# Two buffers of dispatched rows, a later place of the group scatters, and waits by expert in the block loop

**Profile.** One profiled execution on the slowest core, in us unless ns is written; L12 is line 12 of the kernel. 1 busy time (PEld: TensorE's weight loads), 2 busy tenths in 40 slices (PEclk: granted clock), 3 DMA queues, 4 the chain that ended last, 5 costly groups with the idle time before them and its releaser, 6 DMA issues.

```text
span 482.4 us, 6381 instructions
## 1 busy us (share of the span) xinstructions
PE 340.8 (71%) x1788; PEld 272.0 (56%) x1789; DVE 281.2 (58%) x883; ACT 124.1 (26%) x254; POOL 121.9 (25%) x145
## 2 busy tenths in 40 slices
PE   0969696839894796975647450846489988888870
PEld 0757463628683674754535350533189977777750
DVE  3077558777797857878848762035036555554540
ACT  1012117400680104911028200110033432323200
POOL 7020022011302083110540126003303333233232
PEclk9987595958995598975759656575889999999986
DMA  8799941000790020031100002001223333433322
GB/s 278 273 332 335 336 144 47 1 1 1 320 422 31 2 46 6 2 113 38 29 23 0 4 24 52 0 12 29 49 56 60 63 55 56 66 48 62 44 24 31
DMA packets 29266, 42.38 MB, mean 88 GB/s; under 512 B 5965, under 2 KB 26490, under 8 KB 28602
## 3 DMA queue, kind: packets, MB, share of 16 engines
q1 hardware_dynamic: 20038, 33.84, 21.2%
q0 software_dynamic: 7968, 5.92, 8.8%
q10 hardware_dynamic: 1236, 2.33, 1.4%
HBM read 22.17 MB, written 19.86 MB: 87 GB/s over the span
## 4 chain that ended last, share of the span: by engine, by line
PE 31%; DVE 25%; DMA 24%; issue 8%; POOL 7%; ACT 2%; POOLq 1%; ACTq 0%; SPq 0%; DVEq 0%
DMA out_rows<-front,yrow 20%; POOL dispatched L471 6%; PE psA L548 5%; PE psA L584 5%; DVE vmax L1167 4%; PE psB L699 2%; DMA dispatched<-xs,slotu 2%; PE psB L707 2%; DMA mw<-in_posr 2%; PE psB L731 2%; PE psB L537 2%; PE psB L653 1%; DVE v L1177 1%; DVE lnst L1007 1%; PE psB L631 1%
## 5 line engine op out<-in xcount | busy, mean ns | idle before, releaser
L486 POOL DMA_INDIRECT out_rows<-front,yrow x26 | 40.8, 1570 | 94.8 <-DMA out_rows<-front,yrow 69.9
L784 PE MATMUL psA<-mw,hpad 128*128 x208 | 52.7, 398 | 13.4 <-DVE hpad L1336 13.3
L775 PEld LDWEIGHTS psB<-xT,v 128*128 128x128 f32 x416 | 51.6, 196 | 2.8 <-ACT xT L953 1.6
L775 PE MATMUL psB<-xT,v 128*128 128x128 f32 x416 | 52.1, 280 | 0.9 <-ACT xT L953 0.9
L784 PEld LDWEIGHTS psA<-mw,hpad 128*128 128x128 f32 x208 | 38.4, 194 | 22.1 <-issue 17.6
L471 POOL DMA_INDIRECT dispatched<-xs,slotu x24 | 33.0, 1377 | 51.2 <-DVE slotu L1282 45.1
L548 PE MATMUL psA<-tokw,front 128*111 128x256 f32 (+1 forms) x144 | 33.9, 397 | 11.8 <-DMA mw<-in_posr 11.8
L548 PEld LDWEIGHTS psA<-tokw,front 128*111 128x111 f32 (+1 forms) x144 | 25.2, 176 | 19.3 <-issue 11.4
L1336 DVE TENSOR_SCALAR hpad<-psB,mb 128x128 f32<-128x128 f32 x104 | 29.3, 344 | 5.5 <-PE psB L775 4.6
L949 ACT ACTIVATE v<-mw 128x1024 f32 x26 | 27.5, 1057 | 18.3 <-issue 18.3
L423 POOL TENSOR_SCALAR lnv<-lnmv 111x3 f32<-111x3 f32 x16 | 3.8, 239 | 110.5 <-DVE lnmv L1010 110.4
(11 more groups left out here) (230 smaller groups left out, 677.7 us busy)
## 6 DMA issues: line engine op xcount, KB each, us to landing
dispatched<-padrow SPq DMA_DIRECT2D x5, 2470.0 KB, 21.4
mw<-in_mw SPq DMA_DIRECT2D x2, 4096.0 KB, 18.2
front<-in_pat SPq DMA_DIRECT2D x4, 888.0 KB, 5.0
front<-dispatched SPq DMA_DIRECT2D x26, 130.0 KB, 2.1
mw<-in_w1f SPq DMA_DIRECT2D x1, 1024.0 KB, 9.3
mw<-in_w2f SPq DMA_DIRECT2D x1, 1024.0 KB, 10.5
front<-in_mb SPq DMA_DIRECT2D x1, 1024.0 KB, 5.5
out_rows<-hall SPq DMA_DIRECT2D x4, 222.0 KB
```

The costliest lines, as they stand in the source:

```text
L486: p.indirect_dma_start(out=out, out_offset=bass.IndirectOffsetOnAxis(ap=yrow[:, q:q + 1], axis=0), in_=yb[:, j, :], in_offset=None, comput ...
L775: ins = mm(psB[:, j, f * 128:(f + 1) * 128], w1s[:, j, c, f * 128:(f + 1) * 128], xbT[:, j, c, :], start=(c == 0), stop=(c == DC - 1))
L784: ins = mm(psA[:, 2 + j, 0:D], hTe[:, j, f, :], mw2[:, bass.ds(e, 1), f, :], start=(f == 0), stop=(f == FFC - 1))
```

**Starting point.**

| | before |
|---|---|
| time, median of 3 runs (lowest to highest) | 484.61 us (483.04 to 484.62) |
| the profiled execution: its time, its span | 484.19 us, 482.4 us |
| busy TensorE matmul, VectorE, GpSimd | 340.8, 281.2, 121.9 us |
| chain that ended last, by engine: PE, DVE, DMA, issue, POOL | 31%, 25%, 24%, 8%, 7% |
| of it: output scatters (out_rows<-front,yrow) | 20% |
| of it: GpSimd's group scatters (L471) | 6% |
| GpSimd's group scatters L471: number, mean of one | 24, 1377 ns |
| GpSimd's loop scatters L486: number, mean of one | 26, 1570 ns |
| GpSimd's add L423, mean of one; a power L425 in the chain | 239 ns; 0.89 us |

**Task.**

```python
xf = layernorm(h).reshape(-1, 256)              # 1184 tokens
logits = xf @ Wr + br                           # 8 experts
topk_w, topk_idx = top_k(logits, 2)
gate = sum(one_hot(topk_idx, 8) * softmax(topk_w)[..., None], axis=1)
hid = relu(einsum('th,ehf->etf', xf, W1) + b1[:, None, :])    # 256 -> 512
y = einsum('etf,efh->eth', hid, W2) + b2[:, None, :]          # 512 -> 256
out = h + einsum('te,eth->th', gate, y)
```

**Patch.**

`xs` and the scatters' indices `slotu` exist twice, by the group's parity, each with its own semaphore; c_ln3 waits for the scatters of two groups back. In ORDER the two scatter steps move from behind a_out to behind a_ln. In the loop GpSimd reads from a table, for every block, how many stores of each `yb` buffer belong to blocks of preceding experts, and waits for these alone. Six more steps on VectorE compute the table; each idle block gets padding rows of its own behind the output, so that 26*128 rows are cleared there instead of 128.

```diff
 ORDER = ("... b_f2b:2 s_l1:1 a_out:1 "
-         "c_slot:3 a_tok:0 c_slot2:3 a_tok2:0 s_bias:0 b_ln2:1 c_st3:2 b_norm2:1 c_ln3:2 s_fuse:0 b_q:1 "
-         "a_ln:0 c_cols3:2 b_f1a:1 ...
+         "a_tok:0 a_tok2:0 s_bias:0 b_ln2:1 c_st3:2 b_norm2:1 c_ln3:2 s_fuse:0 b_q:1 "
+         "a_ln:0 c_slot:3 c_slot2:3 c_cols3:2 b_f1a:1 ...
-        xs = sb("xs", [PT, NT, DW])
+        xs2 = [sb(f"xs{n}", [PT, NT, DW]) for n in range(2)]
-        slotu = sb("slotu", [PT, 2, NT], U32)
+        slotu = [sb(f"slotu{n}", [PT, 2, NT], U32) for n in range(2)]
...
-            sp.dma_start(out[B * S:, :], padrow[:, 0:D]).then_inc(residual, 16)
+            sp.dma_start(out[B * S:, :].rearrange("(n p) d -> p n d", p=128),
+                         padrow[:, 0:D].unsqueeze(1).to_broadcast([128, NBLK, D])).then_inc(residual, 16)
...
+            pool.wait_ge(turns, TURNS)
             def store(b, q):
                 j = q % 2
+                landed = [pool.value_load(bturn[0:1, n, b:b + 1], min_val=16, max_val=16 * (NBLK // 2))
+                          for n in range(min(b, 2))]
                 need(pool, "ys", b)
                 need(pool, "yrows", b)
-                if b:
-                    pool.wait_ge(y_stored[1 - j], ((b - 1) // 2 + 1) * 16)
+                for n in range(min(b, 2)):
+                    pool.wait_ge(y_stored[n], landed[n])
                 p.indirect_dma_start(out=out, ... compute_op=ALU.add).then_inc(y_stored[j], 16)
...
             def c_ln3(g):
-                if g:
-                    dve.wait_ge(dispatched, 16 * 2 * NT * g)
-                normalise(g, lambda i: row(g, i), xs[:, :, 0:D], 2, "rstd3", "xn3")
+                if g > 1:
+                    dve.wait_ge(dispatched[g % 2], 16 * 2 * NT * (g // 2))
+                normalise(g, lambda i: row(g, i), xs2[g % 2][:, :, 0:D], 2, "rstd3", "xn3")
...
+            d.tensor_tensor(bw[:, 3], bw[:, 2], blkno[:], ALU.mult)
+            turn_step(d.tensor_tensor(bw[:, 4], bw[:, 2], nblk[:, 3, :].unsqueeze(1).to_broadcast([128, NBLK, E]), ALU.mult))
+            turn_step(d.tensor_reduce(bres[:, 2:4], bw[:, 3:5], AX, ALU.add))
+            d.scalar_tensor_tensor(yoff[:], bres[:, 2, :], -128.0, own[:], ALU.mult, ALU.add)
+            turn_step(d.tensor_scalar(turn[:, 1], bres[0:1, 3], 0.5, -0.25, ALU.mult, ALU.add))
+            turn_step(d.tensor_scalar(turn[:, 1], turn[:, 1], MAGIC, -MAGIC, ALU.add, ALU.add))
+            turn_step(d.tensor_tensor(turn[:, 0], bres[0:1, 3], turn[:, 1], ALU.subtract))
+            turn_step(d.tensor_scalar(bturn[:], turn[:, 0:2], 16.0, 16.0, ALU.mult, ALU.max))
...
-                d.tensor_copy(yrow[:, q:q + 1], xb[:, q, D:D + 1])
+                d.tensor_scalar(yrow[:, q:q + 1], xb[:, q, D:D + 1], yoff[:, bass.ds(b, 1)], None, ALU.add)
```

More of the change, by code:

```diff
@@ L57 @@
 ORDER = ("b_spread:2 b_round:2 c_cols4:3 c_rt:3 a_pv:1 c_rank:3 a_pv2:1 b_f2:2 b_f2b:2 s_l1:1 a_out:1 "
-         "c_slot:3 a_tok:0 c_slot2:3 a_tok2:0 s_bias:0 b_ln2:1 c_st3:2 b_norm2:1 c_ln3:2 s_fuse:0 b_q:1 "
-         "a_ln:0 c_cols3:2 b_f1a:1 a_norm:0 c_yv:2 a_cols:0 s_tern:0 b_f1b:1 c_v:2 b_f1c:1 a_proj:0 "
+         "a_tok:0 a_tok2:0 s_bias:0 b_ln2:1 c_st3:2 b_norm2:1 c_ln3:2 s_fuse:0 b_q:1 "
+         "a_ln:0 c_slot:3 c_slot2:3 c_cols3:2 b_f1a:1 a_norm:0 c_yv:2 a_cols:0 s_tern:0 b_f1b:1 c_v:2 b_f1c:1 a_proj:0 "
          "b_f1d:1 c_sc:2 a_proj2:0 a_prod:0 b_amax:1 c_pv:2 a_soft:0 c_ln4:2 ").split()
@@ L209, in vit_tower @@
         idle = sb("idle", [128, NBLK])
+        own = sb("own", [128, NBLK])
+        yoff = sb("yoff", [128, NBLK])
+        turn = sb("turn", [1, 2, NBLK])
+        bturn = sb("bturn", [1, 2, NBLK], I32)
         blkno = sb("blkno", [128, NBLK, E])
         eno = sb("eno", [128, NBLK, E])
-        bw = yc[:].rearrange("p j t -> p (j t)")[:, 0:3 * NBLK * E].rearrange("p (j b e) -> p j b e", b=NBLK, e=E)
-        bres = sb("bres", [128, 2, NBLK])
+        bw = yc[:].rearrange("p j t -> p (j t)")[:, 0:5 * NBLK * E].rearrange("p (j b e) -> p j b e", b=NBLK, e=E)
+        bres = sb("bres", [128, 4, NBLK])
         gate2 = sb("gate2", [128, XBUF, 2])
@@ L244, in vit_tower @@
         sg = {k: Signal(sem(k), n) for k, n in (per | per_block).items()}
-        dispatched, pads, plan = (sem(n) for n in ("dispatched", "pads", "plan"))
+        pads, plan, turns = (sem(n) for n in ("pads", "plan", "turns"))
+        dispatched = [sem(f"dispatched{n}") for n in range(2)]
         x_loaded = [sem(f"x_loaded{n}") for n in range(XBUF)]
@@ L283, in vit_tower @@
         PLAN = 10
+        TURNS = 6
         TERNARY = 6
@@ L345, in _ @@
             sp.wait_ge(plan, PLAN)
-            sp.wait_ge(dispatched, 16 * 2 * G * NT)
+            for j in range(2):
+                sp.wait_ge(dispatched[j], 16 * 2 * NT * (G // 2))
             need(sp, "lg_mm", G - 1)
@@ L380, in _ @@
             p.iota(idle[:], pattern=[[128, NBLK]], base=DUMMY - 128 * LEAST, channel_multiplier=0, allow_small_or_imprecise_dtypes=True)
+            p.iota(own[:], pattern=[[128, NBLK]], base=0, channel_multiplier=0, allow_small_or_imprecise_dtypes=True)
             p.iota(eno[:], pattern=[[0, NBLK], [1, E]], base=0, channel_multiplier=0, allow_small_or_imprecise_dtypes=True)
@@ L462, in c_slot, with dispatch @@
                     pool.wait_ge(pads, 16 * PADS)
-                dispatch(0)
+                dispatch(g, 0)
             def c_slot2(g):
-                dispatch(1)
-            def dispatch(k):
+                dispatch(g, 1)
+            def dispatch(g, k):
                 for i in range(NT):
                     n = ROWS[i]
-                    p.indirect_dma_start(out=disp, out_offset=bass.IndirectOffsetOnAxis(ap=slotu[0:n, k, i:i + 1], axis=0),
-                                         in_=xs[0:n, i, :], in_offset=None).then_inc(dispatched, 16)
+                    p.indirect_dma_start(out=disp, out_offset=bass.IndirectOffsetOnAxis(ap=slotu[g % 2][0:n, k, i:i + 1], axis=0),
+                                         in_=xs2[g % 2][0:n, i, :], in_offset=None).then_inc(dispatched[g % 2], 16)
             in_order(a_ln, b_ln2, b_q, b_amax, c_ln3, c_ln4, c_slot, c_slot2)
-            pool.wait_ge(dispatched, 16 * 2 * NT * G)
+            for j in range(2):
+                pool.wait_ge(dispatched[j], 16 * 2 * NT * (G // 2))
             pool.wait_ge(residual, 16 * (2 * G + 1))
+            pool.wait_ge(turns, TURNS)
             def store(b, q):
                 j = q % 2
+                landed = [pool.value_load(bturn[0:1, n, b:b + 1], min_val=16, max_val=16 * (NBLK // 2))
+                          for n in range(min(b, 2))]
                 need(pool, "ys", b)
                 need(pool, "yrows", b)
-                if b:
-                    pool.wait_ge(y_stored[1 - j], ((b - 1) // 2 + 1) * 16)
+                for n in range(min(b, 2)):
+                    pool.wait_ge(y_stored[n], landed[n])
                 p.indirect_dma_start(out=out, out_offset=bass.IndirectOffsetOnAxis(ap=yrow[:, q:q + 1], axis=0),
@@ L692, in c_cols3 @@
                 pe.wait_ge(biases, 2)
-                to_columns(xs, psB, "xn3", g, "xT3_ps", 2)
+                to_columns(xs2[g % 2], psB, "xn3", g, "xT3_ps", 2)
             def c_yv(g):
@@ L735, in c_cols4 @@
                 need(pe, "h3", g)
-                to_columns(xs, psB, "xn4", g, "xT4_ps", 2)
+                to_columns(xs2[g % 2], psB, "xn4", g, "xT4_ps", 2)
             def c_rt(g):
@@ L966, in _ @@
             d = nc.vector
-            for t in (hA, xnB, am2, mx3, rs3, lgt, xs, lnmv[0], lnmv[1], lnmv[2]):
+            for t in (hA, xnB, am2, mx3, rs3, lgt, xs2[0], xs2[1], lnmv[0], lnmv[1], lnmv[2]):
                 d.memset(t[:], 1.0)
@@ L1227, in c_ln4 @@
             def c_ln4(g):
-                normalise(g, lambda i: row(g, i), xs[:, :, 0:D], 2, "rstd4", "xn4")
+                normalise(g, lambda i: row(g, i), xs2[g % 2][:, :, 0:D], 2, "rstd4", "xn4")
             def c_rt(g):
@@ L1250, in c_rt @@
                 need(dve, "rt", g, 4)
-                d.tensor_scalar(xs[:, :, D], tid[:], float(g * T), None, ALU.add)
-                d.tensor_copy(xs[:, :, D + 1], topf[:, :, 0])
+                d.tensor_scalar(xs2[g % 2][:, :, D], tid[:], float(g * T), None, ALU.add)
+                d.tensor_copy(xs2[g % 2][:, :, D + 1], topf[:, :, 0])
                 for k in range(2):
@@ L1268, in c_rank @@
                 need(dve, "rt", g, 8)
-                inc(d.tensor_copy(xs[:, :, D + 2], gd[:]), "rt")
-                inc(d.tensor_tensor(xs[:, :, D + 3], gd[:], ge[:], ALU.mult), "rt")
+                inc(d.tensor_copy(xs2[g % 2][:, :, D + 2], gd[:]), "rt")
+                inc(d.tensor_tensor(xs2[g % 2][:, :, D + 3], gd[:], ge[:], ALU.mult), "rt")
                 need(dve, "rank_mm", g)
@@ L1281, in c_rank @@
                 need(dve, "rt", g, 14)
-                inc(d.tensor_copy(slotu[:], slotf[:]), "rt")
+                inc(d.tensor_copy(slotu[g % 2][:], slotf[:]), "rt")
```

(12 more changed lines are left out.)

**Forecast.** Serial stretches with GpSimd on the path were taken as the bound: VectorE's waits behind group scatters, and the loop's scatter chain, with TensorE next. 484.6 - 13.5 (pipeline) - 11.3 (loop) gives 460 us, range 453 to 467.

**After the run.** The edit saved 8.2% of the run time.

| | before | after |
|---|---|---|
| time, median of 4 runs each (lowest to highest) | 483.83 us (480.3 to 484.62) | 443.31 us (442.83 to 444.12) |
| ratio, 95% interval | | 0.9177 (0.9128 to 0.9227) |
| profiled execution: span | 482.4 us | 441.6 us |
| first to last start of the 26 loop scatters | 361.2 to 477.0, 115.8 us | 344.4 to 436.3, 91.9 us |

By the medians the kernel takes 40.5 us less (39.8 by the ratio), where the forecast's two terms came to 24.8, and 9.7 us less than the lower end of the range. The page of the changed kernel: span; busy us of each engine; busy tenths and granted clock in 40 slices; the chain by engine; three groups of the list by line.

A forecast was written before the change was run, and what follows sets the result against it.

The forecast's parts named there:

- the forecast's two terms: Pipeline waits of VectorE removed, 13.5 us, and a faster loop of 26 blocks, 11.3 us.
- a chain of scatter, landing, next scatter: Block loop before: 4.57 us a block, 3.86 from a scatter's start to landing and 0.71 to the next start.
- waits at the boundaries between experts: Block loop: an expert has two or three blocks, so the next scatter makes up the wait at a boundary.
- the step that took 4.03 us: Block loop: TensorE as next bound, a block with no stall taking 4.03 us, from 425.89 to 429.92.
- a margin of 0.09 us: Block loop: 4.12 us a block was taken where TensorE's block with no stall was read as 4.03.
- the pace before: Block loop of the old kernel, read as 4.57 us a block.
- Three waits of VectorE: Pipeline, normalisations behind a group's six scatters: idle 4.18, 3.55 and 8.88 us, to give 2.7, 3.3 and 7.5.
- cut for the token matmuls: Pipeline: of the 4.18 us wait only 2.7 was kept, because TensorE is then busy with token matmuls.
- the rival of register loads: Loop: scatters still in sequence, loads behind each landing at 1.10 us add 28.6 us, about 500 us; slower 0.02.
- The larger padding write and the six steps of the plan: Padding rows' larger write and six added plan steps: claimed to run beside other waits; no separate size given.

**Why the forecast was right in kind and too small.**

**The measured outcome.** 483.83 us became 443.31 (ratio 0.9177), where 460 were forecast, within 453 to 467. The main cause is the block loop: with its output scatters no longer held to one at a time, the 26 scatters start within 91.9 us instead of 115.8, 4.63 us a block to 3.67. With the loop's part alone the kernel took 459.89 us, 23.2 less. The rest is the pipeline: with two buffers and the moved scatters alone it took 466.96 us, 16.2 less. The two add up to 39.4 of 40.5 us.

**Right: what bound the loop before.** The forecast read it as a chain of scatter, landing, next scatter. Since the kernel with the strict order kept and only the pipeline changed took 115.5 us from first to last scatter, and the one with only the order eased 91.3, that holds. It also held that waits at the boundaries between experts are made up: with all order between blocks taken away the kernel took 442.58 us, and its scatters 91.1 us.

**Wrong: the step that took 4.03 us, from one second product of TensorE to the next in the old trace, as its time for a block with no stall.** From it, with a margin of 0.09 us that no row backs, came 4.12 us a block and 11.3 us for the loop, where 23.9 were measured. The block chosen for the floor had a stall, in TensorE's weight loads (PEld), not in the matmul row that was read. The timeline of the kernel before has, of VectorE's addition, VectorE's four activations and TensorE's weight loads of that second product:

```profile
426.15 0.42 DVE L1345 TENSOR_TENSOR front<-psA,front 128x256 f32<-128x256 f32 x1 [0.40 <-DMA out_rows<-front,yrow]
...
428.65 1.13 DVE L1336 TENSOR_SCALAR hpad<-psB,mb 128x128 f32<-128x128 f32 x4
...
429.91 1.59 PEld L784 LDWEIGHTS psA<-mw,hpad 128*128 128x128 f32 x8 [0.27 <-issue]
```

The weight loads stood idle for 0.27 us and began when VectorE had just finished its activations (429.78 us). VectorE was late by the 0.40 us for which its addition had waited for a landing, to free the buffer of results: without them it would have finished at 429.38, before TensorE was ready. So the block read as TensorE's own pace was still paced by the scatters. In the changed loop TensorE takes 3.73 us a block, 0.30 less.

The old trace had that pace too, at the loop's start, where TensorE ran ahead of the scatters. Its second products of the first eight blocks start 3.73 or 3.74 us apart (357.47 to 383.60 us), and VectorE's first operations in two blocks without a wait for a landing between them 3.51 us apart:

```profile
361.20 1.89 PE L784 MATMUL psA<-mw,hpad 128*128 x8
...
364.93 1.89 PE L784 MATMUL psA<-mw,hpad 128*128 x8
...
369.32 0.22 DVE L1321 SCALAR_TENSOR_TENSOR gate<-front,bres 128x1 f32<-128x1 f32 x1 [1.53 <-issue]
...
372.83 0.22 DVE L1321 SCALAR_TENSOR_TENSOR gate<-front,bres 128x1 f32<-128x1 f32 x1 [1.10 <-issue]
```

Of the 12.6 us by which the loop's gain was too small, some 7.5 are this stall over 25 blocks, 2.3 the margin, 1.5 the pace before (below), and the rest that the mean of 3.67 us lies under 3.73: TensorE's last two steps have no first product of a later block in them and took 3.52 and 2.53 us.

**Left out: the engine right beside it.** The forecast had no bound for VectorE. Its sequence for one block, with the idle time that no other engine ends, takes 3.52 us, and 4.10 in every fourth block, where its loop jumps back: 3.67 on the mean. With half of TensorE's second product left out, TensorE's busy time in a stretch of 37 us fell from 37.00 to 31.88 us and the scatters still took 91.6 us; with one 0.41 us operation of VectorE left out as well they took 81.2. So VectorE's 3.67 is a floor. TensorE's 3.73 is another in the changed kernel, where it waited for VectorE's activations for only 0.8 us of the loop. What shortening VectorE alone would bring was not tried. The Trainium skill, "Perfetto Trace Analysis", Identifying the Most-Contended Engine, says that the share of matmul busy time is no good measure of how close TensorE is to its roofline, and names the share of weight loads as one that is. In this stretch the first share came down from 100% to 86% and the second from 94% to 77% with no change of pace, so neither alone told the loop's floor.

**A smaller term: the pace before.** 4.57 us a block (3.86 from a scatter's start to its landing, 0.71 to the next start) was one block's reading; the mean over 25 is 4.63, 1.5 us over the loop.

**The pipeline: right, and 3 us short.** Three waits of VectorE, two for a short operation of GpSimd behind a group's six scatters and one for their landing, were taken to give 2.7, 3.3 and 7.5 us; the stretches became 4.3, 2.9 and 9.4 shorter. The first needed no cut for the token matmuls. The last holds 7.0 us of the wait and 2.4 that were not foreseen: TensorE idled 3.70 us instead of 11.16 ahead of the attention's matmuls, and its granted clock in them was 0.72 instead of 0.53. Of the two parts of this edit the move counts: with two buffers but the scatters at their old place the kernel took 457.03 us, 13.7 more than with both.

**Not seen:** the rival of register loads adding 1.10 us behind every landing. GpSimd's loads stand ahead of its waits, successive scatters start down to 1.84 us apart, and with the loads and the waits left out the kernel took 442.58 us, as long as with them. The larger padding write and the six steps of the plan cost nothing that shows either. From the last group's first scatter to the first loop scatter the changed kernel took 29.1 us, 1.0 more than before; but with the pipeline's part alone, which has neither of them, it was 29.1 us too. The 1.0 us is in the loop's first matmuls: 38 of them took 6.24 us at a granted clock of 0.73 before, and 7.22 us at 0.60 in the changed kernel (7.20 us at 0.60 with the pipeline's part alone). Why the clock was lower there stays open.

**What to carry to other kernels.**

When a serial chain is lifted, take the next floor from each engine's own sequence (its operations plus the idle time that no other engine ends, "issue" in these rows), not from a single cycle in the old trace that looks free of stalls: check the weight loads and the other engines in that cycle too, because an engine that is late for the chain's sake passes its delay on. Look for several equal steps in a row, as at the loop's start here (seven of 3.73 or 3.74 us), where the chain had not yet caught up with the engine. List every engine whose sequence comes near that floor. And look first at what stands ahead of a short operation in an engine's program order: moving each group's six scatters behind a 0.9 us operation (a power) brought 13.7 us, and the second buffer that makes the move possible some 1 to 3 by itself.

**What the runs showed of the hardware.**

A shortened wait gave back more than its length: the same 26 matmuls ran at a granted clock of 0.53 behind TensorE's idle time of 11.16 us and at 0.72 behind 3.70 us, and were busy for 10.57 and 8.05 us. In the loop, at a granted clock of 1.00 where it was 0.97 before, this played little part. Two accumulating scatters in flight at once did not slow each other measurably: from start to landing they took 3.8 us (median; 3.6 to 4.4 before with one at a time, 3.6 to 4.3 in the changed kernel where some start 1.84 to 2.6 us apart).
